# Token shift of the second norm by DMA instead of TensorE, its norm on GpSimd, in an eight-core transformer kernel

## The chip, the cores and the metric

The kernel runs on the 8 cores of one Trainium2 chip. Each core has five engines with a queue of their own: PE (TensorE, matmul), DVE (VectorE), ACT (ScalarE), POOL (GpSimd) and SP (SyncE, which here only issues DMAs). The metric is the device time in microseconds of the slowest core, as the median of several runs.

## The reference

The input is 16 sequences of 256 tokens with 128 features. It is normed, goes through a small decoder attention (s) and, on another branch, through two transformer layers; the answer joins them with a gate. One layer, cut to what matters:

```python
def shift_token(t):                       # the upper 64 features come from the token before
    t1, t2 = jnp.split(t, 2, axis=-1)
    t2 = jnp.pad(t2, ((0, 0), (1, 0), (0, 0)))[:, :-1]
    return jnp.concatenate([t1, t2], axis=-1)

def _layer(x, wqkv, qs, ksc, wo, lg, lb, w1, b1, w2, b2):
    h = shift_token(x)
    q, k, v = jnp.split(h @ wqkv, 3, axis=-1)        # 8 heads of 64
    q, k = l2norm(q) * qs, l2norm(k) * ksc
    q, k = rotary_xpos(q, k)
    x = x + local_attention(q, k, v) @ wo            # window of 64, looks one window back
    h = shift_token(x)
    mu = h.mean(-1, keepdims=True); var = h.var(-1, keepdims=True)
    h = (h - mu) / jnp.sqrt(var + 1e-05) * lg + lb
    a, g = jnp.split(h @ w1 + b1, 2, axis=-1)
    return x + (a * gelu(g)) @ w2 + b2

xn = layernorm(x)
s = decoder_attention(xn)
return x + s * silu(layer_1(layer_0(xn)))
```

## The kernel before

Each core takes two sequences, that is four blocks of 128 tokens on the partitions. Two layers over four blocks make eight tiles, numbered n = 0 to 7: tiles 0 to 3 are layer 0, tiles 4 to 7 layer 1; even tiles are the first half of a sequence, odd ones the second. Tile n + 4 needs the answer of tile n. All tiles are in flight together: nothing waits for a whole layer.

The work of a tile, by the names in the code: x_transpose and token_shift, three projections (q_project, k_project, v_project, each three matmuls of 512 columns from split weights), squares and their inverse roots, rotation of q and k (rope on DVE, sum and norm on POOL), q_transpose and k_transpose, scores, maxima, exps on ACT, p_transpose, apply_values, o_transpose, output, and x_add (L862), which adds the output to the residual and writes x_att. Then comes the second norm, on which the change works:

- shift (L1136 on): PE copies the first 64 features of x_att into a PSUM bank by a matmul with the identity (L1151), moves the other 64 down by one token with a shift matrix (L1153), and on odd tiles adds the last row of the tile before (L1156).
- ffn_stats (L868) on DVE: bn_stats over the 128 features in PSUM, then bn_aggr (L750); inverse_std (L444, L446) on POOL; ffn_norm (L753) on DVE from PSUM into hn.
- norm_transpose (L1169) on PE, norm_copy (L661) on ACT, then up (L1185), gelu (L674), hidden (L885), down (L1194) and ffn_add (L894).

Each engine runs its steps in a fixed order. The table ORDER gives each step and item a number, and in_order sorts an engine's steps by it; the numbers come from a planner outside the kernel. Every step waits on semaphores for its inputs and for free buffers, so a step that waits holds up all that stands behind it on its engine. SP loads the weights, then for each layer and sequence moves halves of v (v_mid), two DMAs of 64 rows each, SBUF to SBUF, then stores the answer in four DMAs. Of its loads 14 have 128 rows, and two (b1 and w2) have 114.

In the rows, the tile names are: x_att the residual after attention, hn the normed tile, ka, kb, qa, qb the rotated keys and queries, prob the exponentials, pT their transpose, x_res the residual after the FFN, gl the gelu, gate the answer. A (128x512) tile is 512 columns on each of 128 partitions.

Of the kernel before, what the change touches and what calls it, by code (L numbers as in the profile page):

```python
# [35 lines left out]
QK_SCALE = 8.0  # L36
EXP_SET = "natural_log_exp_and_others"
# [1297 lines left out]
```

## Time and profile before

| | us |
|---|---|
| median of 3 runs | 121.51 (121.49 to 121.52) |
| the profiled execution: its time | 122.14 |
| the profiled execution: its span on the slowest core | 120.4 |
| spans of the 8 cores | 118.9 to 120.4 |
| PE busy | 106.3 (88%) |
| ACT busy | 93.7 (78%) |
| DVE busy | 83.0 (69%) |
| POOL busy | 66.6 (55%) |
| DMA queues: mean share of 16 engines | 18.4% |

The span is the time from the first to the last instruction of one core; the execution's time has some 1.7 us more around it. TensorE's granted clock is the full 2.4 GHz on all cores, all through. Busy shares are means over the span: the first 9 us wait for weights, and the last 8 us are one tile's chain. The DMA queues are nearly empty from 25 us on, but for v_mid and the answer.

### The profile page before, as it was taken

Reading aid. Unit: us, or ns where it says so; the run is one execution under the profiler, and the core shown is the slowest. Engines: PE = TensorE matmul, PEld = TensorE weight load, DVE = VectorE, ACT = ScalarE, POOL = GpSimd, SP = SyncE. Lnnn points to the kernel's source line nnn. Section 1 sums busy time; section 2 is a strip of 40 time slices with the busy share of each in tenths; the row PEclk is TensorE's granted clock in tenths of the full one; section 3 lists DMA queues with packets and bytes.
Section 4 is the critical chain, followed back from the end, with each engine's and each line's share of the span. In section 5 each row is a group of like instructions: output and inputs, shape, how many; then the busy total and the mean of one; then the engine's idle time right before and its main releaser. Section 6 shows DMA issues by size and latency. Waiting matters only on the chain.

```text
span 120.4 us, 3324 instructions; the slowest of 8 cores (118.9 to 120.4 us)
## 1 busy us (share of the span) xinstructions
PE 106.3 (88%) x1134; PEld 86.9 (72%) x1134; DVE 83.0 (69%) x229; ACT 93.7 (78%) x251; POOL 66.6 (55%) x136
## 2 busy tenths in 40 slices
PE   6948999899997899899899999998989899899790
PEld 4625868578697689598678778877767778689570
DVE  1448999986597864589858935978694056474673
ACT  4137679869999799649989999979959989793450
POOL 0500988988874899654782893486398200341200
PEclk9999999999999999999999999999999999999999
DMA  4689986400000000300000030000000003000001
GB/s 64 165 254 342 308 273 172 111 3 0 5 3 0 5 0 0 89 5 0 0 0 3 19 77 0 5 0 0 0 5 0 0 5 89 3 5 25 21 1 44
DMA packets 3744, 6.33 MB, mean 53 GB/s; under 512 B 542, under 2 KB 1694, under 8 KB 3728
## 3 DMA queue, kind: packets, MB, share of 16 engines
q1 hardware_dynamic: 3728, 6.12, 18.4%
q8 instruction: 9, 0.15, 0.5%
q14 instruction: 7, 0.06, 0.2%
HBM read 4.79 MB, written 0.26 MB: 42 GB/s over the span
## 4 chain that ended last, share of the span: by engine, by line
PE 44%; POOL 16%; DVE 12%; ACT 10%; issue 9%; DMA 6%; SPq 1%; DVEq 1%; POOLq 1%; ACTq 0%
DMA wqkv_sb<-in_wqkv 6%; PE psum L1185 5%; PE psum L1095 5%; PE psum L1133 4%; PE psum L1116 4%; POOL qa L488 3%; PE psum L1124 2%; PE psum L1048 2%; PE psum L997 2%; PE psum L1040 2%; POOL qa L482 2%; POOL ka L495 2%; POOL rstd L446 2%; PE psum L1081 2%; PE psum L1005 2%
## 5 line engine op out<-in xcount | busy, mean ns | idle before, releaser
L637 ACT ACTIVATE prob<-psum,nmax 128x128 f32<-128x128 f32 x64 | 17.7, 380 | 1.6 <-DVE nmax L835 1.4
L1185 PE MATMUL psum<-hnT,w_sb 128*114 128x128 f32 (+1 forms) x96 | 14.5, 281 | 0.4 <-DVE hidT L885 0.2
L525 ACT ACT_TABLE_LOAD x10 | 12.8, 1283 | 0.9 <-PEq L1328 0.7
L997 PE MATMUL psum<-wqkv_hi,hT_hi 128*128 128x512 f32 x24 | 11.5, 479 | 2.2 <-issue 1.8
L1185 PEld LDWEIGHTS psum<-hnT,w_sb 128*114 128x114 f32 (+1 forms) x96 | 11.8, 177 | 1.9 <-issue 0.8
L495 POOL TENSOR_TENSOR ka<-ka,kb 128x512 f32<-128x512 f32 x8 | 10.2, 1275 | 4.6 <-DVE kb L828 4.6
L444 POOL TENSOR_SCALAR var_eps<-mean_var 128x1 f32<-128x1 f32 x12 | 2.8, 234 | 17.9 <-DVE mean_var L750 17.7
L482 POOL TENSOR_TENSOR qa<-qa,qb 128x512 f32<-128x512 f32 x8 | 10.2, 1274 | 3.8 <-DVE qb L819 3.8
L835 DVE TENSOR_REDUCE nmax<-psum 128x4 f32<-128x512 f32 x16 | 10.4, 684 | 2.2 <-PE psum L1086 2.2
L885 DVE SCALAR_TENSOR_TENSOR hidT<-psum,b_sb,gl 114x128 f32<-114x128 f32 (+1 forms) x24 | 8.1, 348 | 4.8 <-ACT gl L674 4.5
L674 ACT ACTIVATE gl<-psum,b_sb 114x128 f32<-114x128 f32 (+1 forms) x24 | 8.5, 366 | 3.1 <-PE psum L1185 2.3
L646 ACT ACTIVATE pT<-psum 128x512 f32<-128x512 f32 x16 | 9.3, 613 | 0.5 <-PE psum L1095 0.5
L1095 PE MATMUL psum<-ident,prob 128*128 128x128 f32 x64 | 9.5, 276 | 0.2 <-ACT prob L637 0.2
L1002 PE MATMUL psum<-wqkv_lo,hT_hi 128*128 128x512 f32 x24 | 9.6, 399 | 0.0
L964 PE MATMUL psum<-warm 128*128 128x256 bf16 x50 | 8.3, 319 | 1.2 <-DVE warm L729 1.2
L1117 PE MATMUL psum<-v_sb,pT 128*64 128x65 f32 x128 | 9.2, 225 | 0.0
L1133 PE MATMUL psum<-wo_sb,oT 128*128 128x128 f32 x64 | 8.7, 279 | 0.2 <-ACT oT L653 0.2
L501 POOL TENSOR_TENSOR ka<-ka,k_rnorm 128x512 f32<-128x512 f32 x8 | 8.3, 1043 | 0.7
L488 POOL TENSOR_TENSOR qa<-qa,q_rnorm 128x512 f32<-128x512 f32 x8 | 8.3, 1043 | 0.7
L454 POOL TENSOR_TENSOR wqkv_lo<-wqkv_sb,wqkv_hi 128x512 fp32r<-128x512 f32 x4 | 5.1, 1276 | 6.3 <-ACT wqkv_hi L547 6.3
L1095 PEld LDWEIGHTS psum<-ident,prob 128*128 128x128 f32 x64 | 7.3, 141 | 1.7 <-ACT prob L637 0.9
L1005 PE MATMUL psum<-wqkv_hi,hT_lo 128*128 128x512 f32 x21 | 8.4, 400 | 0.0
(132 smaller groups left out, 314.6 us busy)
## 6 DMA issues: line engine op xcount, KB each, us to landing
wqkv_sb<-in_wqkv SPq DMA_DIRECT2D x6, 256.0 KB, 10.8
v_mid<-v_sb SPq DMA_DIRECT2D x8, 130.0 KB, 2.3
w_sb<-in_w SPq DMA_DIRECT2D x1, 682.0 KB
wo_sb<-in_wo SPq DMA_DIRECT2D x1, 512.0 KB, 10.1
late_sb<-in_late SPq DMA_DIRECT2D x1, 450.5 KB, 9.6
decode_sb<-in_decode SPq DMA_DIRECT2D x1, 448.0 KB, 7.9
rotate_sb<-in_rotate SPq DMA_DIRECT2D x1, 384.0 KB, 7.1
w_sb<-in_w SPq DMA_DIRECT2D x1, 342.0 KB
```

The costliest lines, as they stand in the source:

```text
L482: pool.tensor_tensor(qa[:, n % 2], qa[:, n % 2], qb[:, n % 2], ALU.add).then_inc(q_summed, 1)
L488: pool.tensor_tensor(heads(qa[:, n % 2]), heads(qa[:, n % 2]), q_rnorm[:, n % NT, :].unsqueeze(2).broadcast_to([P, HEADS, DH]), ALU.mult). ...
L495: pool.tensor_tensor(ka[:, n % 2], ka[:, n % 2], kb[:, n % 2], ALU.add).then_inc(k_summed, 1)
L525: act.preload_act_table_set(name)
L637: ins = act.activation(prob[:, n % 2, e, j * P:(j + 1) * P], S[e][:, j * P:(j + 1) * P], ACT.Exp, bias=nmax[:, n % 2, e, j:j + 1])
L835: dve.tensor_reduce(nmax[:, n % 2, e, :], S[e].rearrange("p (j k) -> p j k", j=4), AXX, ALU.max, negate=True).then_inc(nmax_ready, 1)
L997: pe.matmul(bank, hi, wqkv_hi[:, l, i], start=True, stop=False)
L1002: last = pe.matmul(bank, hi, wqkv_lo[:, l, i], start=False, stop=n == 0)
L1005: last = pe.matmul(bank, lo, wqkv_hi[:, l, i], start=False, stop=True)
L1095: ins = pe.transpose(S[e][:, c * P:(c + 1) * P], prob[:, n % 2, e, c * P:(c + 1) * P], ident[:])
L1133: ins = pe.matmul(O[:, 0:D], oT[:, n % 2, c, :], wo_sb[:, l, c, :], start=c == 0, stop=c == NCH - 1)
L1185: ins = pe.matmul(bank[0:H, cols], w1_sb[:, l, f], hnT[:, n % 2], start=True, stop=True)
```

## The change

For tiles 0 to 5 (MOVED = TILES - 2 = 6) the shift matmuls are gone. SP moves 127 rows of the upper half of x_att (64 columns of 4 bytes, 256 B a row) one partition down into a new buffer x_moved, which has a slot for even and one for odd tiles; row 0 of the odd slot comes by a second DMA from the tile before, row 0 of the even slot is zero for good. DVE takes statistics of the halves apart: of the unmoved half right after x_add (half_stats), of the moved half when the DMA has landed (ffn_stats), and joins them. POOL norms the halves (row_norm). Tiles 6 and 7 keep the old way. All of ORDER is new; of it only the lines of the two new steps and of two that the prediction speaks of are shown.

```diff
+MOVED = TILES - 2
...
-        "q_square": [52, 102, 133, 186, 307, 359, 428, 473],
+        "q_square": [56, 97, 125, 185, 293, 346, 421, 467],
...
-        "exps_odd": [160, 202, 249, 342, 408, 468, 508, 547],
+        "exps_odd": [163, 199, 244, 339, 407, 469, 507, 552],
...
+        "row_norm": [246, 294, 359, 419, 491, 551],
+        "half_stats": [231, 286, 335, 408, 480, 531],
...
-        stats = sb("stats", [P, NT + TILES, 6])
+        stats = sb("stats", [P, NT + TILES, 12])
...
+        x_moved = sb("x_moved", [P, TPS, HALF])
...
+        row_moved = [sem(f"row_moved{t}") for t in range(TPS)]
...
-            for m in range(LAYERS * SEQS):
-
+            def values_middle(m):
...
+            def move_edge(n):
+
+
+                sp.wait_ge(x_done, n)
+                if n >= 2:
+                    sp.wait_ge(hn_ready, n - 1)
+                sp.dma_start(x_moved[0:1, 1, :], x_att[P - 1:P, n % NT - 1, HALF:D]).then_inc(row_moved[1], 16)
+
+            def move_rows(n):
+
+                sp.wait_ge(x_done, n + 1)
+                if n >= 2:
+                    sp.wait_ge(hn_ready, n - 1)
+                sp.dma_start(x_moved[1:P, n % TPS, :], x_att[0:P - 1, n % NT, HALF:D]).then_inc(row_moved[n % TPS], 16)
+
+            values_middle(0)
+            move_rows(0)
+            move_edge(1)
+            move_rows(1)
+            values_middle(1)
+            move_rows(2)
+            move_edge(3)
+            move_rows(3)
+            values_middle(2)
+            move_rows(4)
+            move_edge(5)
+            move_rows(5)
+            values_middle(3)
...
+            def row_norm(n):
+
+                pool.wait_ge(rstd_made, NT + n + 1)
+                if n >= 2:
+                    pool.wait_ge(hnT_ready, n - 1)
+                for cols, part in ((slice(0, HALF), x_att[:, n % NT, 0:HALF]), (slice(HALF, D), x_moved[:, n % TPS, :])):
+                    ins = pool.tensor_scalar(hn[:, n % 2, cols], part, mean_var[:, NT + n, 0:1],
+                                             rstd[:, NT + n:NT + n + 1], ALU.subtract, ALU.mult)
+                ins.then_inc(hn_ready, 1)
...
+            dve.memset(x_moved[0:1, 0, :], 0.0)
...
+                if l and t == 0:
+                    dve.wait_ge(row_moved[0], 16 * (u // TPS + 1))
                 if l:
-                    dve.wait_ge(shifted, n - NT + TPS - t)
+                    dve.wait_ge(row_moved[1], 32 * (u // TPS + 1))
                     dve.wait_ge(b2_added, n - NT + 1)
...
+            def half_stats(n):
+
+                dve.wait_ge(x_done, n + 1)
+                dve.bn_stats(stats[:, NT + n, 0:6], x_att[:, n % NT, 0:HALF])
+
             def ffn_stats(n):
 
-                dve.wait_ge(shifted, n + 1)
-                dve.bn_stats(stats[:, NT + n, :], ffn_banks(n)[0][:, 0:D])
-                variance(NT + n)
+                if n < MOVED:
+                    t = n % TPS
+                    dve.wait_ge(row_moved[t], (16, 32)[t] * (n // TPS + 1))
+                    dve.bn_stats(stats[:, NT + n, 6:12], x_moved[:, t, :])
+                    variance(NT + n, 12)
+                else:
+                    dve.wait_ge(shifted, n - MOVED + 1)
+                    dve.bn_stats(stats[:, NT + n, 0:6], ffn_banks(n)[0][:, 0:D])
+                    variance(NT + n)
...
-                elif n == TILES - 1:
+                else:
                     pe.wait_ge(hid_ready, NHC * (n - 1))
-                elif n:
-                    pe.wait_ge(hid_ready, NHC * n)
-                else:
-                    pe.wait_ge(late_loaded, 16)
-                    pe.wait_ge(dec_added, SEQS)
...
                     pe.wait_ge(ffn_done, n)
+                else:
+                    pe.wait_ge(dec_added, SEQS)
                 pe.transpose(ffn_banks(n)[1][:, 0:P], hn[:, n % 2], ident[:]).then_inc(hnT_ready, 1)
```

What moves in the order is seen at three places. The first is PE at tile 3, from the shift (L1151 to L1156) to the transpose of hn (L1169); L1048 is k_transpose, L1095 p_transpose, and L997 to L1005 a projection. Before:

```order
L1151 MATMUL psum<-x_att,ident 128x64
L1153 MATMUL psum<-x_att,late_sb 128x64
L1156 MATMUL psum<-x_att,late_sb 1x64
L1048 MATMUL psum<-ident,ka 128x128 x4
L1095 MATMUL psum<-ident,prob 128x128 x4
L997 MATMUL psum<-wqkv_hi,hT_hi 128x512
L1002 MATMUL psum<-wqkv_lo,hT_hi 128x512
L1005 MATMUL psum<-wqkv_hi,hT_lo 128x512
L1095 MATMUL psum<-ident,prob 128x128 x4
L1169 MATMUL psum<-ident,hn 128x128
```

After, PE at the same tile, from the row behind output to the transpose of hn (L1223 now; L1041 is x_transpose, L1097 q_transpose, L1152 p_transpose, L1105 k_transpose, L1054 to L1062 a projection):

```order
L1041 MATMUL psum<-ident,x_res 128x128
L1097 MATMUL psum<-ident,qa 128x128 x4
L1152 MATMUL psum<-ident,prob 128x128 x4
L1054 MATMUL psum<-wqkv_hi,hT_hi 128x512
L1059 MATMUL psum<-wqkv_lo,hT_hi 128x512
L1062 MATMUL psum<-wqkv_hi,hT_lo 128x512
L1054 MATMUL psum<-wqkv_hi,hT_hi 128x512
L1059 MATMUL psum<-wqkv_lo,hT_hi 128x512
L1062 MATMUL psum<-wqkv_hi,hT_lo 128x512
L1152 MATMUL psum<-ident,prob 128x128 x4
L1105 MATMUL psum<-ident,ka 128x128 x4
L1223 MATMUL psum<-ident,hn 128x128
```

The three shift matmuls are gone, and a second projection now stands ahead of the transpose of hn.

The second place is DVE at tile 2, from x_add (x_att) through the statistics of the second norm to the rotation of tile 5's keys (ka, kb). Before:

```order
L862 TENSOR_TENSOR x_att<-psum,xn 128x128
L779 TENSOR_TENSOR hT_lo<-psum,hT_hi 64x128 x2
L868 BN_STATS stats<-psum 128x6
L750 BN_AGGR mean_var<-stats 128x2
L753 TENSOR_SCALAR hn<-psum,mean_var,rstd 128x128
L827 TENSOR_TENSOR ka<-psum,rope_l 128x512
L828 TENSOR_TENSOR kb<-psum,rope_l 128x512
```

After, the same stretch of DVE:

```order
L908 TENSOR_TENSOR x_att<-psum,xn 128x128
L914 BN_STATS stats<-x_att 128x6
L823 TENSOR_TENSOR hT_lo<-psum,hT_hi 64x128 x2
L921 BN_STATS stats<-x_moved 128x6
L794 BN_AGGR mean_var<-stats 128x2
L871 TENSOR_TENSOR ka<-psum,rope_l 128x512
L872 TENSOR_TENSOR kb<-psum,rope_l 128x512
```

The norm itself has left DVE; the second statistics (L921) wait for the DMA, and the rotation stands behind them.

The third place is POOL at tile 4, around the last tile's q and k (q_sum of tile 7 writes qa from qa and qb; the four rows on newton and q_rnorm are q_inverse). Before:

```order
L488 TENSOR_TENSOR qa<-qa,q_rnorm 128x512
L444 TENSOR_SCALAR var_eps<-mean_var 128x1
L446 TENSOR_TENSOR rstd<-var_eps,minus_half 128x1
L482 TENSOR_TENSOR qa<-qa,qb 128x512
L461 TENSOR_TENSOR newton<-q_ssq_c,q_guess 128x8
L463 TENSOR_TENSOR newton<-newton,q_guess 128x8
L465 TENSOR_SCALAR newton<-newton 128x8
L467 TENSOR_TENSOR q_rnorm<-newton,q_guess 128x8
```

After, the same stretch of POOL:

```order
L521 TENSOR_TENSOR qa<-qa,q_rnorm 128x512
L515 TENSOR_TENSOR qa<-qa,qb 128x512
L477 TENSOR_SCALAR var_eps<-mean_var 128x1
L479 TENSOR_TENSOR rstd<-var_eps,minus_half 128x1
L544 TENSOR_SCALAR hn<-x_att,mean_var,rstd 128x64
L544 TENSOR_SCALAR hn<-x_moved,mean_var,rstd 128x64
L494 TENSOR_TENSOR newton<-q_ssq_c,q_guess 128x8
L496 TENSOR_TENSOR newton<-newton,q_guess 128x8
L498 TENSOR_SCALAR newton<-newton 128x8
L500 TENSOR_TENSOR q_rnorm<-newton,q_guess 128x8
```

The inverse deviation of tile 4 has moved behind q_sum of tile 7, with the two half norms after it, ahead of q_inverse.

## Rows read from the trace of the kernel before

**Rows 1.** The page, busy us, share of the span and instructions of each engine.

```profile
PE 106.3 (88%) x1134; PEld 86.9 (72%) x1134; DVE 83.0 (69%) x229; ACT 93.7 (78%) x251; POOL 66.6 (55%) x136
```

**Rows 2.** Busy us of each engine in two stretches; clock, DMA share, GB/s.

```profile
core 2: us, PE busy (x) PEld busy (x) DVE busy (x) ACT busy (x) POOL busy (x), PEclk, DMA share, GB/s
60.00:70.00 10.00, 9.54 (x121) 7.94 (x120) 7.65 (x18) 9.35 (x22) 6.86 (x16) 1.00 0.10 23
80.00:90.00 10.00, 8.38 (x102) 6.91 (x102) 7.87 (x21) 8.53 (x26) 6.92 (x16) 1.00 0.01 2
```

**Rows 3.** The page, the chain that ended last, share of the span by engine.

```profile
PE 44%; POOL 16%; DVE 12%; ACT 10%; issue 9%; DMA 6%; SPq 1%; DVEq 1%; POOLq 1%; ACTq 0%
```

**Rows 4.** PE in order of time (start, duration; idle before), tiles 2 and 3.

```profile
58.99 0.43 PE L1151 MATMUL psum<-x_att,ident 128*128 128x64 f32 x2 [0.38 <-DVE x_att L862]
...
59.46 0.47 PE L997 MATMUL psum<-wqkv_hi,hT_hi 128*128 128x512 f32 x1
...
74.16 0.27 PE L1169 MATMUL psum<-ident,hn 128*128 128x128 f32 x1
```

**Rows 5.** PE in order of time, the shift of tile 5 and what follows it.

```profile
101.62 0.33 PE L1151 MATMUL psum<-x_att,ident 128*128 128x64 f32 x2
...
102.31 0.44 PE L1095 MATMUL psum<-ident,prob 128*128 128x128 f32 x2
```

**Rows 6.** DVE and PE in order of time, tile 7 from x_att to hn.

```profile
109.44 0.29 DVE L862 TENSOR_TENSOR x_att<-psum,x_res 128x128 f32<-128x128 f32 x1 [0.26 <-PE psum L1133]
...
110.69 0.30 DVE L868 BATCH_NORM_STATS2 stats<-psum 128x6 f32<-128x128 f32 x1 [0.95 <-PE psum L1156]
...
112.24 0.41 DVE L753 TENSOR_SCALAR hn<-psum,mean_var,rstd 128x128 f32<-128x128 f32 x1
...
112.70 0.33 PE L1169 MATMUL psum<-ident,hn 128*128 128x128 f32 x1 [0.75 <-DVE hn L753]
```

**Rows 7.** Groups by line and shape: busy us, mean ns of one, idle before.

```profile
L510 POOL TENSOR_TENSOR x_res<-x_att,late_sb 128x128 f32<-128x128 f32 x8 | 3.2, 411 | 3.3 <-DVE x_att L862 3.3
L465 POOL TENSOR_SCALAR newton<-newton 128x8 f32<-128x8 f32 x16 | 3.1, 196 | 1.4
```

**Rows 8.** Issue to landing, us: v_mid's own (its tile), and out (the page).

```profile
DMA to landing us min/median/max: 2.2/2.3/4.5
out<-gate SPq DMA_DIRECT2D x4, 64.0 KB, 1.5
```

**Rows 9.** DMA packets: whole span; then q1 from 108 to 110, 48 to 53.

```profile
DMA packets 3744, 6.33 MB, mean 53 GB/s; under 512 B 542, under 2 KB 1694, under 8 KB 3728
q1 hardware_dynamic: 144, 0.07, 11.3%
q1 hardware_dynamic: 160, 0.27, 23.6%
```

**Rows 10.** PE in order of time, tile 4: a projection, four transposes, the next.

```profile
84.34 0.39 PE L997 MATMUL psum<-wqkv_hi,hT_hi 128*128 128x512 f32 x1
...
85.03 0.60 PE L1040 MATMUL psum<-ident,qa 128*128 128x128 f32 x4
...
85.47 0.38 PE L1095 MATMUL psum<-ident,prob 128*128 128x128 f32 x2
```

**Rows 11.** DVE in order of time, tile 2's x_att and the next rotation.

```profile
58.65 0.29 DVE L862 TENSOR_TENSOR x_att<-psum,xn 128x128 f32<-128x128 f32 x1
...
61.80 0.68 DVE L827 TENSOR_TENSOR ka<-psum,rope_l 128x512 f32<-128x512 f32 x1
```

**Rows 12.** ACT and POOL in order of time, tile 4.

```profile
82.58 2.17 ACT L637 ACTIVATE prob<-psum,nmax 128x128 f32<-128x128 f32 x8
...
84.69 0.22 POOL L444 TENSOR_SCALAR var_eps<-mean_var 128x1 f32<-128x1 f32 x1
...
85.00 0.57 POOL L446 TENSOR_TENSOR rstd<-var_eps,minus_half 128x1 f32<-128x1 f32 x1
```

**Rows 13.** ACT in order of time, ahead of the last table load.

```profile
104.81 0.46 ACT L661 ACTIVATE hnT<-psum,late_sb 128x128 f32<-128x128 f32 x1 [0.34 <-PE psum L1169]
105.28 1.28 ACT L525 ACT_TABLE_LOAD   x1
```

More of the change, by code:

```diff
@@ new lines @@
+        "apply_values": [190, 233, 291, 368, 424, 498, 526, 564],
+        "output": [215, 266, 325, 392, 458, 516, 542, 579],
+        "shift": [548, 586],
+        "norm_transpose": [249, 295, 364, 423, 496, 557, 566, 599],
+        "up": [255, 259, 264, 303, 307, 313, 370, 374, 382, 431, 433, 443, 522, 525, 537, 562, 569, 575, 577, 591,
+        596, 605, 607, 610],
+        "down": [272, 322, 389, 448, 550, 587, 613, 617],
+        "keep_busy_late": [589, 621, 622, 624],
+        "round_weights": [35, 46, 58, 227, 232, 237],
@@ new lines @@
+        603, 609, 612, 615],
+        "silu_tanh": [565, 597, 619, 626],
+        "in_stats": [10, 14, 78, 81],
+        "in_norm": [21, 26, 100, 107],
+        "hT_rest": [38, 57, 114, 139, 283, 338, 405, 460],
+        "tables": [53, 54, 150, 200],
+        "k_rope": [88, 122, 162, 224, 292, 348, 415, 488],
+        "k_sums": [72, 129, 173, 213, 315, 361, 420, 484],
+        "k_clip": [87, 138, 177, 217, 319, 383, 426, 487],
+        "q_sums": [76, 119, 167, 202, 311, 355, 434, 474],
+        "dec_bias": [85, 160],
@@ new lines @@
+        "q_clip": [86, 133, 172, 219, 314, 360, 441, 479],
+        "q_rope": [61, 110, 143, 206, 302, 366, 427, 470],
+        "dec_max": [104, 179],
+        "dec_inverse": [118, 218],
+        "dec_add": [134, 243],
+        "max_even": [154, 191, 234, 323, 390, 451, 497, 536],
+        "max_odd": [157, 192, 241, 331, 401, 456, 501, 539],
+        "x_add": [222, 274, 333, 399, 465, 521, 546, 584],
+        "ffn_stats": [238, 287, 344, 411, 482, 544, 555, 588],
+        "ffn_norm": [563, 595],
@@ new lines @@
+        "q_inverse": [96, 142, 188, 228, 330, 371, 462, 495],
+        "q_sum": [77, 132, 180, 214, 310, 376, 444, 475],
+        "q_norm": [113, 153, 193, 235, 336, 387, 466, 500],
+        "k_norm": [126, 165, 205, 270, 347, 403, 438, 514],
+        "add_b2": [254, 318, 362, 430, 518, 523, 549, 585],
+        "inverse_sums": [196, 247, 296, 372, 440, 505, 529, 568],
+        "norm_values": [197, 250, 300, 373, 442, 506, 532, 570],
+        "o_transpose": [203, 253, 305, 379, 446, 510, 535, 574],
```

150 lines of the change are left out of this document (56 added, 94 removed).

## Prediction

> **What bounds the kernel now.** I read first the page's busy times, then busy time by stretch, then the chain that ended last, then PE's and DVE's rows in order of time. PE is busy 88% of the span and ACT 78% [rows 1]; in the middle, where both layers overlap, both are nearly full: 9.54 and 9.35 of 10 us from 60 to 70 [rows 2]. The chain is 44% PE, and the rest changes between POOL, DVE and ACT [rows 3]. So no single engine bounds: PE is the fullest, but it follows the latencies of a static order, and a step that comes later than the order supposes stops the whole engine behind it.
>
> The shift is PE work on that row. At tile 2 PE idles 0.38 us for x_att and then spends 0.47 us on the shift (58.99 to 59.46) [rows 4] (tile 4 is alike); an odd tile has the edge matmul too: 0.69 us at tile 5 (101.62 to 102.31) [rows 5]. Ahead of the transpose of hn PE idles 0.75 us at tile 7 [rows 6], where nothing else is left to do, but not at tile 3 [rows 4], nor at 1 and 2: there other tiles' work covers the way to hn.
>
> **What it removes and adds.** Off PE for tiles 0 to 5: 3 x 0.47 + 3 x 0.69 = 3.5 us, and two waits of 0.38 (tiles 2 and 4), 4.2 us together [rows 4, 5]. Off DVE go six norms of 0.41 and six statistics of 0.30 [rows 6]; two half statistics come for each, of 0.30 at most, so DVE loses or gains little. On POOL come two half norms a tile: between 0.20 (128x8) and 0.41 (128x128) each [rows 7], I take 0.3, the middle, so 0.6 a tile. SP issues nine transfers more. The pair of v_mid for layer 1's first sequence now stands behind tile 3's move; its reader is applied two tiles later, which hides it (were it not hidden, PE would wait at apply_values). The wait for dec_added moves to the norm's transpose of tile 0, after a DVE step done by then: nothing. The edge row waits only for the tile before, and is sent early: nothing. x_add of layer 1 waits for moves of layer 0, long landed: nothing.
>
> **The new way from x_att to hn.** Today, at tile 7: x_att is written at 109.73, statistics start at 110.69, PE takes hn at 112.70 [rows 6]. That is 3.0 us, of which 2.0 from the statistics on. The new way is 0.1 to the queue, the landing, then those 2.0 less the DVE norm (0.4) plus two POOL halves (0.6), that is 2.2.
>
> The landing is the open price. The trace has two near rows: v_mid, SBUF to SBUF, 2.2 to 2.3 us once the loads are over (4.5 while they ran), and out, 1.5 us [rows 8]. But both have 64 or 128 rows; the new transfer has 127. How a transfer is split is seen in the packets. One out transfer of 128 rows is 144 packets on q1, and a v_mid pair of 2 x 64 rows is 160: each has 16 packets besides its rows, one for each engine [rows 9]. The whole run has 542 packets under 512 B [rows 9]: 114 are b1's rows of 48 B, 26 transfers of 64 or 128 rows end in 26 x 16 = 416, and 12 remain for the two loads of 114 rows (b1, w2), 6 each. So 114 = 6 x 19 rows went to 6 engines, the largest number up to 16 that divides them. 127 is a prime: one engine takes all.
>
> The Trainium skill (DMA: Bandwidth & Descriptors, Why a DMA increments its semaphore by 16 and not by 1) states that rule, and names 127 partitions as a case on one engine. The trace agrees for 114 rows; no run shown has 127. By the page the landing is the long one below; without it the v_mid row's 2.3 would stand.
>
> The time for 127 packets in one queue: out's 144 packets took 11.3% of 16 engines over 2 us, 25 ns each; with 256 B instead of 512, between half of that and all of it, 1.6 to 3.2 us [rows 9]. What does not go with the rows: out's 1.5 less its nine packets an engine (0.2) is 1.3; v_mid's 2.3 less its share (23.6% of 16 x 5 us over 160 packets is 118 ns, five packets an engine, 0.6) is 1.7 [rows 8, 9]. So 2.9 to 4.9; I take 1.7 + 1.8 = 3.5, as the fixed part of the same kind of transfer and a packet nearer the half. x_att to hn is then 0.1 + 3.5 + 2.2 = 5.8 us, not 3.0.
>
> **What covers it.** I put PE's new order beside durations of today: a projection 0.69 (84.34 to 85.03), four transposes 0.44 (85.03 to 85.47) [rows 10]. At tile 3 the new order has, between output and the norm's transpose, one transpose of x, eight of prob, four each of q and k and two projections: 0.1 + 4 x 0.44 + 2 x 0.69 = 3.2 us. Tile 1 has about 4.1, tile 2 about 4.0, and the x transposes' copies on ACT put some 0.5 us more into these. x_att ends some 0.5 us after the output. The covers fit a way of about 4 us, so a landing of about 2.
>
> By tile, in us on the end:
> - Tile 0: ACT's exponentials and table load hold this FFN anyway: +0.2.
> - Tile 1: 5.8 against a cover of 4.1: PE waits 1.7 where it waited for nothing; 0.7 of shift is gone. Part of the rest, 0.1, falls on later waits: +0.9.
> - Tile 2: 5.8 against 4.5 (the order waits for POOL's q there): 1.3, less 0.85 for shift and wait: +0.4. DVE is held too: its statistics wait for the landing with k_rope of tile 5 behind, which today starts 2.9 us after x_att's end (58.94 to 61.80) [rows 11], and would start at 0.1 + 3.5 + 0.45 = 4.0. That 1.1 us lies beside PE's own wait.
> - Tile 3: 5.8 against 3.2: 2.6, less 0.7; but it moves into the stretch from 80 to 90, where PE has 1.6 us idle today [rows 2], and takes those: +0.3.
> - Tile 4: the last tile's q_square goes ahead of exps_odd5: half of 2.17 us, 1.1, earlier [rows 12]; the shift and its wait are gone, 0.85. Against that POOL gets the inverse deviation (0.22 + 0.57 with gaps: 0.87) and two halves (0.6) in between q_sum and q_inverse, and waits some 0.5 for the landing, 2.0 in all on the chain to the last k [rows 12]: 0.0.
> - Tile 5 and the end: shift5 leaves PE's row between output6 and the last transposes; its norm is done long before, so the table load that follows at 105.28 today, after a wait of 0.34 and 0.46 of norm_copy [rows 13], comes 0.8 earlier; o_copy7 gets norm_copy6 ahead of it, 0.4: -0.4.
>
> Sum: 0.2 + 0.9 + 0.4 + 0.3 + 0.0 - 0.4 = **+1.4 us**. The profiled execution took 122.14 us (span 120.4 and 1.7 around it), so 123.5 there; it lies 0.63 above the median, so 121.51 + 1.4 = **122.9 us**.
>
> **The rivals.**
> - **The landing is as short as v_mid's** (not slower). If 127 rows spread over many engines, or short packets overlap, 2.3 us: hn comes after 4.6. Tile 1 then waits 0.5 and saves 0.7 (-0.2), tile 2 waits 0.1 (-0.75), tile 3 waits 1.2, hidden, and saves 0.4, tile 0 nothing, tile 4 does not wait on POOL (-0.5), the end -0.4: -2.2, 119.3 us. Between 2.3 and 3.5 us the sum goes by 3.0 us for each us of landing; it decides at 3.0 us. For it: the rows of both shown transfers [rows 8], and covers that fit 2 us. Against it: the six end packets [rows 9].
> - **A short packet costs what a 512 B one does**: landing 4.9, 1.4 more, at 3.0 for each us: +1.4 + 4.2, 127.1 us. Against it: end packets and short rows are in the 25 ns mean already.
> - **A wash**: a landing near 3.0, all shortfalls cancelled by what PE gives back: 121.5 us.
>
> **How the numbers follow.** Forecast 0.49, its own range 121.8 to 124.6 (landing 3.1 to 4.0); the long packet 0.12; the wash 0.09; the short landing 0.30. About 0.2% (0.24 us) is what a measurement of this kernel can tell from no change. So slower 0.49 + 0.12 = 0.61, same 0.09, faster 0.30. The range reaches into both rivals: from 119.2 (about 0.12 left out below) to 125.2 (0.08 above).
>
> **What would show it.** In the profile after: x_moved's time from issue to landing near 3.5 us, and end packets that are fewer than 16 for these transfers; DVE idle ahead of the statistics on x_moved at tiles 1 to 3; PE idle ahead of the norm's transpose at the same tiles, 1 us or more each, and POOL's var_eps waiting for DVE there; shift gone from PE for tiles 0 to 5; ACT's last table load earlier against the last output. Wrong would be: a landing of 2.3 us or less, or these waits there and the time still shorter, since PE then had more slack than its busy share tells.

## The result: 9% slower, and the profile after

The changed kernel takes **132.78 us** (median of 4 runs, 132.43 to 132.89) against 121.52 beside it: ratio 1.0918, 95% interval 1.0888 to 1.0948. That is 11.3 us more. The prediction, 122.9 us with a range of 119.2 to 125.2, had the sign and was 9.9 us too low.

The page of the profiled execution (132.7 us, span 130.9): busy times of the engines, granted clock in 40 slices, DMA packets, chain by engine and by line.

```profile
PE 110.2 (84%) x1104; PEld 88.0 (67%) x1104; DVE 82.0 (63%) x230; ACT 93.7 (72%) x251; POOL 73.6 (56%) x148
...
PEclk9999999999999689999999998569999999999999
...
DMA packets 4608, 6.52 MB, mean 50 GB/s; under 512 B 1406, under 2 KB 2558, under 8 KB 4592
...
PE 42%; DMA 19%; DVE 10%; POOL 9%; ACT 9%; issue 7%; SPq 2%; POOLq 1%; DVEq 0%; ACTq 0%
DMA x_moved<-x_att 13%; PE psum L1239 8%; DMA decode_sb<-in_decode 6%; PE psum L1190 4%; POOL hn L544 3%; PE psum L1173 3%; PE psum L1181 3%; ACT prob L680 3%; PE psum L1138 3%; PE psum L1248 2%; PE psum L1054 2%; PE psum L1126 2%; POOL rstd L479 2%; PE psum L1059 2%; DVE nmax L879 1%
```

PE has 30 matmuls fewer than in [rows 1] and yet more busy time. The clock row, full throughout the middle before, has two dips. And the chain [rows 3] has a new member, the landing of x_moved, 13% of the span. The same in stretches of the slowest core, columns as in [rows 2]:

```profile
40.00:50.00 10.00, 7.66 (x46) 6.74 (x46) 3.98 (x12) 5.82 (x13) 8.70 (x14) 0.83 0.00 0
...
60.00:70.00 10.00, 7.97 (x75) 6.33 (x76) 6.93 (x18) 8.26 (x25) 7.30 (x17) 1.00 0.02 6
...
80.00:90.00 10.00, 8.19 (x91) 7.01 (x91) 5.20 (x13) 3.91 (x8) 6.26 (x11) 0.66 0.01 2
```

From 60 to 70 PE falls from 9.54 us to 7.97 at full clock; from 80 to 90 the clock is 0.66 and ACT, 8.53 before, is busy 3.91. Where PE stops is seen in its rows at the hn transposes of tiles 0 to 3 (start, duration, idle before), which answer to [rows 4, 6]:

```profile
43.00 0.33 PE L1223 MATMUL psum<-ident,hn 128*128 128x128 f32 x1 [2.31 <-POOL hn L544]
...
55.57 0.33 PE L1223 MATMUL psum<-ident,hn 128*128 128x128 f32 x1 [1.69 <-POOL hn L544]
...
67.44 0.50 PE L1054 MATMUL psum<-wqkv_hi,hT_hi 128*128 128x512 f32 x1 [1.25 <-DVE kb L872]
...
68.36 0.33 PE L1223 MATMUL psum<-ident,hn 128*128 128x128 f32 x1
...
81.79 0.48 PE L1223 MATMUL psum<-ident,hn 128*128 128x128 f32 x1 [3.13 <-POOL hn L544]
...
84.13 2.05 PE L1239 MATMUL psum<-hnT,w_sb 128*114 128x128 f32 x8
```

At tile 2 PE takes hn without a wait, but one projection (L1054) earlier it has waited 1.25 us for DVE's kb, the rotation of tile 5's keys. The last row is the up step behind the longest gap: eight matmuls in 2.05 us, where they take 1.13 at full clock (in the kernel with filling matmuls, below). The landings, as pieces of the chain (start, length), and POOL's half norms (min/median/max ns), which answer to [rows 8] and [rows 7]:

```profile
36.65 3.50 DMA x_moved<-x_att
...
62.07 3.46 DMA x_moved<-x_att
```

```profile
L544 POOL TENSOR_SCALAR hn<-x_att,mean_var,rstd x6: 593/594/601, 41.8 to 112.4; 128x64 f32<-128x64 f32 x6
L544 POOL TENSOR_SCALAR hn<-x_moved,mean_var,rstd x6: 577/579/592, 42.3 to 112.9; 128x64 f32<-128x64 f32 x6
```

The landing is 3.5 us, as predicted; a half norm is 0.59 and 0.58 us, twice the 0.3 supposed. DVE at tile 2, where k_rope stands behind the statistics [rows 11]:

```profile
62.07 0.23 DVE L914 BATCH_NORM_STATS2 stats<-x_att 128x6 f32<-128x64 f32 x1
...
65.55 0.23 DVE L921 BATCH_NORM_STATS2 stats<-x_moved 128x6 f32<-128x64 f32 x1 [2.47 <-DMA x_moved<-x_att]
...
66.09 0.69 DVE L871 TENSOR_TENSOR ka<-psum,rope_l 128x512 f32<-128x512 f32 x1
66.70 0.68 DVE L872 TENSOR_TENSOR kb<-psum,rope_l 128x512 f32<-128x512 f32 x1
```

So PE's 1.25 us at tile 2 are the landing too, by way of DVE's queue: kb ends at 67.38 and the projection starts at 67.44.

From these starts comes the table that carries the rest: us from one tile's x_att to the next, and from x_att's start to PE's hn transpose ("way").

| kernel | 0 to 1 | 1 to 2 | 2 to 3 | 3 to 4 | 4 to 5 | 5 to 6 | 6 to 7 | sum | way, tiles 0 to 4 |
|---|---|---|---|---|---|---|---|---|---|
| before | 10.3 | 11.2 | 11.2 | 12.8 | 11.7 | 7.4 | 7.6 | 72.3 | 3.6 3.3 3.3 4.3 4.8 |
| changed | 12.6 | 12.8 | 13.4 | 17.4 | 11.7 | 6.9 | 8.7 | 83.6 | 6.7 6.6 6.6 6.6 6.6 |

Counted from tile 0's x_att, the changed kernel is 11.4 us behind at tile 7's, 10.7 of them already at tile 4's (56.2 against 45.5).

### The profile page after: what moved, and what is told of

Same layout as the page of the kernel before. It is cut to its first block, busy times and chain, and to the rows that moved or that the text cites. A ratio compares the mean times of both kernels' runs of the same rounds, so it can differ in the third digit from the quotient of the medians.

```text
span 130.9 us, 3289 instructions; the slowest of 8 cores (128.0 to 130.9 us)
## 1 busy us (share of the span) xinstructions
PE 110.2 (84%) x1104; PEld 88.0 (67%) x1104; DVE 82.0 (63%) x230; ACT 93.7 (72%) x251; POOL 73.6 (56%) x148
## 2 busy tenths in 40 slices
DMA packets 4608, 6.52 MB, mean 50 GB/s; under 512 B 1406, under 2 KB 2558, under 8 KB 4592
## 4 chain that ended last, share of the span: by engine, by line
PE 42%; DMA 19%; DVE 10%; POOL 9%; ACT 9%; issue 7%; SPq 2%; POOLq 1%; DVEq 0%; ACTq 0%
DMA x_moved<-x_att 13%; PE psum L1239 8%; DMA decode_sb<-in_decode 6%; PE psum L1190 4%; POOL hn L544 3%; PE psum L1173 3%; PE psum L1181 3%; ACT prob L680 3%; PE psum L1138 3%; PE psum L1248 2%; PE psum L1054 2%; PE psum L1126 2%; POOL rstd L479 2%; PE psum L1059 2%; DVE nmax L879 1%
## 5 line engine op out<-in xcount | busy, mean ns | idle before, releaser
L1239 PE MATMUL psum<-hnT,w_sb 128*114 128x128 f32 (+1 forms) x96 | 15.4, 300 | 0.9 <-ACT hnT L704 0.7
L1239 PEld LDWEIGHTS psum<-hnT,w_sb 128*114 128x114 f32 (+1 forms) x96 | 13.0, 195 | 2.6 <-ACT hnT L704 1.5
L1054 PE MATMUL psum<-wqkv_hi,hT_hi 128*128 128x512 f32 x24 | 11.4, 474 | 2.5 <-DVE kb L872 1.2
L568 ACT ACT_TABLE_LOAD x10 | 12.8, 1283 | 0.9 <-PEq L1382 0.7
L1174 PE MATMUL psum<-v_sb,pT 128*64 128x65 f32 x128 | 10.0, 236 | 0.0
L1152 PE MATMUL psum<-ident,prob 128*128 128x128 f32 x64 | 9.5, 277 | 0.5 <-ACT prob L680 0.5
L704 ACT ACTIVATE hnT<-psum,late_sb 128x128 f32<-128x128 f32 x8 | 3.7, 463 | 7.7 <-PE psum L1223 7.7
L1223 PE MATMUL psum<-ident,hn 128*128 128x128 f32 x8 | 2.7, 340 | 7.4 <-POOL hn L544 7.3
L1143 PE MATMUL psum<-kT,qT 64*64 64x128 f32 x128 | 8.9, 281 | 0.0
L1174 PEld LDWEIGHTS psum<-v_sb,pT 128*64 128x64 f32 x128 | 8.9, 149 | 0.0
```

The source lines that it names most:

```text
L568: act.preload_act_table_set(name)
L1054: pe.matmul(bank, hi, wqkv_hi[:, l, i], start=True, stop=False)
L1152: ins = pe.transpose(S[e][:, c * P:(c + 1) * P], prob[:, n % 2, e, c * P:(c + 1) * P], ident[:])
L1174: ins = pe.matmul(o[WIN:P], w[:, WIN:P], v_sb[:, u, h, :], start=True, stop=True)
L1239: ins = pe.matmul(bank[0:H, cols], w1_sb[:, l, f], hnT[:, n % 2], start=True, stop=True)
```

## The experiments

Twelve kernels ran, each with the kernel before beside it (121.55 to 121.65 us in these comparisons).

**1. The order with the old way.** All of the changed ORDER, with PE's shift and DVE's norm as before; tile 0's statistics and inverse deviation stand 6.5 and 3 numbers later. Two of its lines:

```diff
-        "shift": [223, 278, 339, 403, 466, 545, 553, 587],
+        "shift": [243.5, 274.5, 333.5, 399.5, 465.5, 543.5, 548, 586],
-        "ffn_norm": [237, 290, 348, 414, 484, 555, 571, 598],
+        "ffn_norm": [246, 294, 359, 419, 491, 551, 563, 595],
...
```

> The changed kernel's order with the way of the kernel before: every tile's shift is again two or three matmuls on PE and its norm one instruction of DVE, at the places in the order where the changed kernel has x_att's rows moved and the norm on POOL; nothing else differs. Theory 1 (the longer way from x_att to hn, not the order, costs the 11.3 us): the PE gaps ahead of the hn transposes (7.3 us over 4) go, the granted clock is 1.00 all through, and the time is that of the kernel before or up to 2 us more, 121 to 124. Theory 2 (the order, worked out for other durations, is itself bad): 128 or more, with idle time at other lines. Where between 124 and 128 it ends gives the shares of the two.

Measured 127.44 us, +5.9 (ratio 1.0473, 1.0428 to 1.0518): between the two. The signs that theory 1 names didn't come either: PE still waits 1.6 us ahead of tile 0's hn transpose, and on three of the eight cores the clock fell once (0.986). The order isn't free with a shift on PE. The largest part lies at tile 0, whose shift stands at 243.5, behind the decoder's last sum, for which PE waits 0.8 us: from its x_att to tile 1's it is 12.8 us on the slowest core, 10.3 before. What that means shows only beside experiments 2, 9 and 10.

**2. The old order with the new way.** The changed kernel on ORDER of the kernel before, with two lines added to it, and shift and norm on DVE left for tiles 6 and 7 only:

```diff
+        "row_norm": [237, 290, 348, 414, 484, 555],
+        "half_stats": [219.5, 276.5, 335.5, 396.5, 463.5, 521.5],
```

> The changed kernel's way (move, half statistics, half norms on POOL) in the order of the kernel before: norms on POOL at the old norms' places, half statistics right behind x_add, all else as before. Theory 1 (the new order gives the landing cover, so without it the loss is larger): PE waits 2.5 to 3 us ahead of the hn transposes of tiles 0 to 4, the clock falls after most of them, 133 to 137. Theory 2 (the new order is the cause of about half the loss, as it costs 5.9 us with the old way): 125 to 130.

Measured **147.22 us**, +25.7 (1.2098, 1.2052 to 1.2144), above even theory 1. PE's waits by line (total, times, longest) and the clock:

```profile
PE psum L1223 <- POOL hn L544: 14.4, 6, 4.7
...
PEclk9999999999995697557996599999998799999999
```

So the new order is no culprit: with the long way it saves 14.4 us (147.22 to 132.78). It moves work between x_att and the hn transpose, and still not enough.

**3. A landing on 16 engines.** The move of 127 rows in two:

```diff
-                sp.dma_start(x_moved[1:P, n % TPS, :], x_att[0:P - 1, n % NT, HALF:D]).then_inc(row_moved[n % TPS], 16)
+                for a, b in ((0, 112), (112, P - 1)):
+                    sp.dma_start(x_moved[a + 1:b + 1, n % TPS, :],
+                                 x_att[a:b, n % NT, HALF:D]).then_inc(row_moved[n % TPS], 16)
```

> The changed kernel with each move of 127 rows cut into one of 112 rows and one of 15. Theory 1 (one DMA engine carries all 127 rows, and the landing of 3.5 us is on the path): the first part lands like v_mid's 64 rows, in about 2.3 us, the second is issued 0.6 us behind it, so both are there after about 2.9 us; 0.6 us less in each of tiles 0 to 5, 3 to 4 us in all, and more if PE's shorter gap keeps the granted clock up: 126 to 130. Rival (the landing's length has another cause, or isn't on the path): the landing stays at 3.5 us or the time at 132 to 133.5, the second issue of 0.6 us being lost.

Measured 130.14 us (1.0689, 1.0645 to 1.0733), 2.6 less than the changed kernel, inside theory 1. On all cores DVE's statistics on x_moved start 1.0 us sooner after x_att at tiles 1 to 3 (2.8 to 2.9 instead of 3.7 to 3.8), but not at tile 0 (3.9 to 4.4 instead of 3.8 to 3.9; on the slowest core the chain has a landing of 3.21 us there). The page's landings (KB each, median us) and packets:

```profile
x_moved<-x_att SPq DMA_DIRECT2D x6, 28.0 KB, 1.8
x_moved<-x_att SPq DMA_DIRECT2D x6, 3.8 KB, 2.0
...
DMA packets 4788, 6.52 MB, mean 51 GB/s; under 512 B 1586, under 2 KB 2738, under 8 KB 4772
```

A move of 127 rows is 128 packets under 512 B (670 in experiment 12, which has one such move, against 542 before), so one end packet, one engine. The two parts have 30 packets more in each of six moves (1586 less 1406), 16 + 15 end packets in place of 1. The Trainium skill (DMA: Bandwidth & Descriptors, Why a DMA increments its semaphore by 16 and not by 1) states the rule that the prediction weighed, the largest number of engines up to 16 that divides the rows. The end packets, 1 for 127 rows and 31 for 112 and 15 together, agree with it; the landings are 3.5, 1.8 and 2.0 us.

**4. The half norms on DVE.** row_norm taken from POOL's steps (first pair) and put among DVE's (second), at the same numbers:

```diff
-                    "row_norm": row_norm, "add_b2": add_b2}):
+                    "add_b2": add_b2}):
...
-                    "x_add": x_add, "half_stats": half_stats, "ffn_stats": ffn_stats,
+                    "x_add": x_add, "half_stats": half_stats, "row_norm": row_norm, "ffn_stats": ffn_stats,
```

> The changed kernel with the two half norms on DVE in place of POOL, at the same places in the order. Theory 1 (the way from x_att to hn is on the path, and POOL's 1.17 us for the two halves is a part of it): two halves on DVE take 0.2 to 0.3 us each, so the way is some 0.6 to 0.8 us shorter in each of six tiles and the time 127 to 129.5, more if the clock stays up. Rival (the halves on POOL are covered, or DVE's queue is as late as POOL's): 132 to 133.5.

Measured 136.06 us, 3.3 *more* (1.1188, 1.1148 to 1.1227): both theories miss. DVE's queue at tile 2:

```profile
66.59 0.21 DVE L784 BATCH_NORM_AGGREGATE mean_var<-stats 128x2 f32<-128x12 f32 x1
66.83 0.69 DVE L861 TENSOR_TENSOR ka<-psum,rope_l 128x512 f32<-128x512 f32 x1
67.44 0.68 DVE L862 TENSOR_TENSOR kb<-psum,rope_l 128x512 f32<-128x512 f32 x1
68.04 0.68 DVE L836 TENSOR_REDUCE q_ssq<-q_sq 128x8 f32<-128x512 f32 x1
68.63 0.91 DVE L924 TENSOR_SCALAR hn<-x_att,mean_var,rstd 128x64 f32<-128x64 f32 x1
69.45 0.30 DVE L924 TENSOR_SCALAR hn<-x_moved,mean_var,rstd 128x64 f32<-128x64 f32 x1
```

A half costs 0.30 us on DVE, half of POOL's, but it stands in the order behind three instructions, 0.6 us apart, that the wait for the landing has pushed together. From the aggregate to hn it is 3.2 us here (66.59 to 69.75), 2.5 with POOL (65.85 to 68.31 in the changed kernel), whose queue is free; the way of tiles 1 to 3 grew to 7.0 us and more, and every core's clock fell in two to four places (0.936 to 0.961). It shows where DVE was late, not what POOL's price is; experiments 7, 10 and 11 do that.

**5. Keeping PE busy.** 8, 6 and 12 matmuls on zeros ahead of the hn transposes of tiles 0, 1 and 3:

```diff
+            def fill_wait(i):
+                n = FILLED[i]
+                pe.wait_ge(*((ffn_done, n) if n else (dec_added, SEQS)))
+                pe.matmul(ffn_banks(n)[1][:, 0:512], warm[:, 0:P], warm[:], start=True, stop=True)
```

> The changed kernel with 8, 6 and 12 matmuls of 512 bf16 columns on zeros (some 0.21 us each, results not used) put on PE ahead of the hn transposes of tiles 0, 1 and 3, where PE idles 2.3, 1.7 and 3.1 us. Theory 1 (what PE's idling costs is, besides the gap itself, the granted clock that falls to half behind it): the clock stays at 1.00 in all stretches and the time falls by what cores of the changed kernel with and without the second fall differ by (128.0 against 130.9 us: 2.9) and by 1 to 2 us for the first: 128 to 130. Rival (the clock's fall is an effect that costs nothing, as other engines are the bound there): the clock at 1.00 and the time unchanged or longer, 132.5 to 134.

Measured 130.07 us (1.0685, 1.0642 to 1.0728), 2.7 less, just above the upper end of theory 1. First PE at tile 3 with the filling, then two cores of the changed kernel (span, mean clock):

```profile
78.31 2.75 PE L1034 MATMUL psum<-warm 128*128 128x512 bf16 x12
81.58 0.33 PE L1231 MATMUL psum<-ident,hn 128*128 128x128 f32 x1 [0.53 <-POOL hn L546]
...
82.92 1.13 PE L1247 MATMUL psum<-hnT,w_sb 128*114 128x128 f32 x8
```

```profile
core 2: 128.0 us, clock 0.987
core 3: 130.9 us, clock 0.961
```

hn comes no earlier, since the fill does no useful work; yet the stretch from tile 3's x_att to tile 4's falls from 17.4 to 14.7 us. In the changed kernel the clock fell to 0.5, that is 1.2 of 2.4 GHz, behind gaps of 2.3 and 3.1 us; core 2, which had only the first fall, is 2.9 us shorter than core 3, which had both. On cores 2 and 4, whose clock stayed at tile 3, that stretch is 14.7 us in the changed kernel too. And over its four executions the cores with a mean clock of 0.999 or 1.000 have spans of 126.5 to 127.9 us, those with 0.961 of 130.6 to 131.1: the clock's price shows without any filling. The Trainium skill (TensorE: Matmul & The Clock Gate, HAM oscillation) describes this pattern, a PE that waits for a DMA and starts what follows at half its clock. These rows agree.

**6. Both repairs together**, the edits of 3 and 5.

> The moves cut into 112 and 15 rows together with the 26 filling matmuls. Each alone took 2.6 to 2.7 us off. If the shorter landing and the kept clock are two separate parts of the loss: 127 to 128. If the shorter landing gained only by having fewer falls of the clock (so that both are the same part): 129 to 130.5.

Measured 130.55 us (1.0732, 1.0700 to 1.0764), no better than either: as a time it says that they don't add. The cores tell more: where the clock stayed (0.997 to 1.000) the spans are 125.7 to 127.1 us, less than the 127.3 to 128.1 of experiment 5; on cores 2, 3 and 6 it fell at tile 0 in spite of the filling, which there waits 1.4 to 2.3 us for the decoder's last sum itself (128.1 to 129.2). The slowest core makes the time. So whether the parts are separate is inconclusive from the time.

**7. No landing.** Moves and their waits out, statistics and half norms read x_att, so the token shift of the second norm is left out for tiles 0 to 5:

```diff
-                    dve.bn_stats(stats[:, NT + n, 6:12], x_moved[:, t, :])
+                    dve.bn_stats(stats[:, NT + n, 6:12], x_att[:, n % NT, HALF:D])
...
-                for cols, part in ((slice(0, HALF), x_att[:, n % NT, 0:HALF]), (slice(HALF, D), x_moved[:, n % TPS, :])):
+                for cols, part in ((slice(0, HALF), x_att[:, n % NT, 0:HALF]), (slice(HALF, D), x_att[:, n % NT, HALF:D])):
```

> The changed kernel without its moves: both halves of the statistics and of the norm read x_att itself, so the second half isn't shifted (the token shift ahead of the second norm is left out), and nothing waits for a landing; order, POOL's two half norms and PE's work are those of the changed kernel. The landing takes 3.5 us of the 6.6 us from x_att to PE's hn transpose. Theory 1 (the landing causes the loss, and the order costs only because it was laid out for it): the way falls to 3 to 4.5 us, PE's gaps and the falls of the clock go, 121 to 124. Theory 2 (the order and POOL's halves cost the larger part by themselves): 125 to 129, PE waiting for other things.

Measured **124.03 us** (1.0202, 1.0172 to 1.0232). The landings cost 8.75 us of the 11.3; 2.5 stay without them. The clock is 0.997 or more on every core.

**8. Tile 5 alone, in the old order**, where the way is 10.0 us long:

```diff
-        "shift": [223, 278, 339, 403, 466, 545, 553, 587],
+        "shift": [223, 278, 339, 403, 466, 553, 587],
+        "half_stats": [521.5],
```

> The kernel before, with tile 5 alone moved by DMA and normed in two halves (on DVE), in the old order. From x_att to its hn transpose it has 10.0 us before, so a landing of 3.5 us is covered. Theory (the landing costs only where the order has no cover; PE's saved shift of 0.69 us counts, since PE is the bound there): 120.6 to 121.3. Rival (two more DVE instructions, or the wait for the landing in DVE's queue, cost what PE gains): 121.4 to 122.5.

Measured 121.66 us (1.0025, 0.9992 to 1.0057): no difference, as the rival has it, but not for its reason. Nobody waits for the landing; PE's rows, to be read beside [rows 5]:

```profile
100.66 1.06 PE L1156 MATMUL psum<-wo_sb,oT 128*128 128x128 f32 x8
102.00 0.66 PE L1118 MATMUL psum<-ident,prob 128*128 128x128 f32 x4 [0.28 <-ACT prob L646]
103.11 0.66 PE L1118 MATMUL psum<-ident,prob 128*128 128x128 f32 x4 [0.45 <-ACT prob L646]
```

The shift's 0.69 us are gone, and PE waits 0.28 and 0.45 us for ACT's exponentials in their place (before: only 0.21 ahead of the second four). Tile 7's x_att comes 72.2 us after tile 0's, as before.

**9. No shift at all, old order**, the ceiling of what a free move could give there; for tiles 0 to 5, and in the norm alike:

```diff
-                dve.bn_stats(stats[:, NT + n, :], ffn_banks(n)[0][:, 0:D])
+                dve.bn_stats(stats[:, NT + n, :], x_att[:, n % NT, :])
```

> The kernel before with the token shift of tiles 0 to 5 left out: their statistics and norms read x_att itself on DVE, PE's shift matmuls of these tiles are gone, and nothing is put in their place. It is the ceiling of what a free move could bring in this order. The prediction's first term (PE is the bound, so the 4.2 us of shift matmuls come off the time): 117.2 to 118. Rival (PE's saved time turns into waits for ACT and DVE, as with tile 5 alone, where 0.69 us gave nothing): 119.5 to 121.5.

Measured **122.94 us**, 1.4 *slower* than before (1.0104, 1.0058 to 1.0150), outside both. In three of its six executions the clock fell once on some core (123.53 to 123.97 us), in the other three on none (122.30 to 122.35). In the profiled one it fell on cores 1, 3 and 6; on core 6, the slowest, between 9 and 15 us, ahead of all that the edit touches.

So without a fall the kernel is still 0.7 us slower than before. But it isn't the clean ceiling that I meant. The norm reads x_att in SBUF now, no longer a PSUM bank, and on every core it takes some 1.1 us at tiles 1 and 2 (0.41 before, [rows 6]); core 6, tiles 1 and 3:

```profile
50.89 1.11 DVE L754 TENSOR_SCALAR hn<-x_att,mean_var,rstd 128x128 f32<-128x128 f32 x1
...
75.25 0.35 DVE L754 TENSOR_SCALAR hn<-x_att,mean_var,rstd 128x128 f32<-128x128 f32 x1 [0.48 <-POOL rstd L447]
```

Behind these two norms the stretch to the next x_att grows by 0.5 and 0.7 us. At tiles 3, 4 and 5 the norm takes 0.35 us and PE's shift is gone, and the stretches are 12.8, 11.7 and 7.5 us, as before; only tile 0's is shorter, by 0.3 to 0.4. So at these four tiles PE's shift and waits are worth at most 0.4 us in the old order; what they are worth at tiles 1 and 2 this run doesn't show.

**10. No shift, new order**, norm in one DVE instruction (the edit of 9 on the changed ORDER; here the norms take 0.34 to 0.43 us):

> The same in the changed kernel's order, with its norms as one instruction on DVE at the places of POOL's half norms; again no shift for tiles 0 to 5. Against the kernel without moves but with POOL's halves (124.0 us) it shows what the halves cost, against the old order without shift what the order itself costs. If the order causes the 2.5 us that were left without the landing: 123 to 124.5. If POOL's halves cause them: 119 to 121.5.

Measured **121.89 us** (1.0028, 1.0010 to 1.0046), a little above the band named for POOL's halves and well under that for the order. Beside experiment 7 this leaves 2.1 us (124.03 less 121.89) for POOL's halves and the second statistics, and 0.3 for the order, less what the missing shift gives back in it.

**11. One half norm left out:**

```diff
-                for cols, part in ((slice(0, HALF), x_att[:, n % NT, 0:HALF]), (slice(HALF, D), x_moved[:, n % TPS, :])):
+                for cols, part in ((slice(HALF, D), x_moved[:, n % TPS, :]),):
```

> The changed kernel with the first of POOL's two half norms left out (the first half of hn stays zero for tiles 0 to 5); moves, order and all waits remain. The way from x_att to the hn transpose is 0.59 us shorter, 6.0 instead of 6.6. By the landing's measure (8.75 us for six landings of 3.5 us) a way shorter by 0.59 us in six tiles gives 1.5 us: 131 to 131.6. If POOL's halves are covered: 132.5 to 133. If the clock's falls hang on the length of the gap: 128.5 to 130.5.

Measured 130.30 us (1.0728, 1.0691 to 1.0766), 2.5 less than the changed kernel for 0.59 us in each of six tiles: the third case, more than the landing's mean rate. POOL's price is on the path; the 2.5 us hold a part of the clock's price, as its cores have mean clocks of 0.973 to 0.987 against 0.961 to 0.987.

**12. Tile 2 alone, in the old order**, half norms on DVE:

```diff
-        "shift": [223, 278, 339, 403, 466, 545, 553, 587],
+        "shift": [223, 278, 403, 466, 545, 553, 587],
+        "half_stats": [335.5],
```

> The kernel before with tile 2 alone moved by DMA (one move of 127 rows, half norms on DVE), in the old order, where tile 2 has 3.3 us from x_att to its hn transpose. The prediction's term for tile 2 was 0.4 us: 121.9. By what the changed way costs in the old order (17.6 instead of 11.2 us from tile 2's x_att to tile 3's): 3 us of wait and more behind it, with a fall of the clock, 125 to 128.

Measured 126.98 us (1.0447, 1.0418 to 1.0475): **5.4 us for one uncovered move.** (The prediction's 0.4 counted the new order's cover, which is not here.) DVE, then PE:

```profile
61.17 0.23 DVE L883 BATCH_NORM_STATS2 stats<-x_moved 128x6 f32<-128x64 f32 x1 [2.78 <-DMA x_moved<-x_att]
...
62.68 1.02 DVE L761 TENSOR_SCALAR hn<-x_att,mean_var,rstd 128x64 f32<-128x64 f32 x1 [1.00 <-POOL rstd L453]
```

```profile
64.13 0.47 PE L1192 MATMUL psum<-ident,hn 128*128 128x128 f32 x1 [3.35 <-DVE hn L761]
64.34 0.77 PE L1020 MATMUL psum<-wqkv_hi,hT_hi 128*128 128x512 f32 x1
```

PE waits 3.35 us, and the projection behind it takes 0.77 instead of 0.47, at the lower clock. Tile 3's x_att comes 16.1 to 17.5 us after tile 2's instead of 11.2, and next to nothing of that is given back later. Two prices ride on the wait: in this kernel's other executions cores whose clock stayed at 1.000 have spans of only 122.4 to 123.1 us, and the first half norm took 1.02 us, the one of tile 5 in experiment 8 0.31.

The main runs side by side, in us:

| | old order | new order |
|---|---|---|
| shift on PE, norm on DVE | 121.55 | 127.44 |
| shift left out, norm on DVE | 122.94 | 121.89 |
| no move, halves on POOL | | 124.03 |
| the move by DMA, halves on POOL | 147.22 | 132.78 |

## Why the prediction was wrong, step by step

Read down the right column from its second row, the 11.3 us are, but for 0.1, 0.3 (order, and no shift) + 2.1 (halves) + 8.75 (landing). Experiment 5 takes 2.7 us off by keeping the clock. The sum of +1.4 was 8.2 us of losses (0.2, 1.7, 1.3, 2.6, 2.0, 0.4) less 6.7 us of relief, up to rounding. The losses without the clock's part, 2.1 + 8.75 - 2.7, are 8.2 too; that is luck, since they lie at other tiles than forecast. Where they lie shows in us from x_att to x_att, slowest core of each run:

| kernel | 0 to 1 | 1 to 2 | 2 to 3 | 3 to 4 | 4 to 7 |
|---|---|---|---|---|---|
| before | 10.3 | 11.2 | 11.2 | 12.8 | 26.7 |
| no shift, new order (10) | 9.0 | 11.6 | 12.0 | 12.6 | 26.5 |
| no move, halves on POOL (7) | 9.9 | 11.8 | 12.8 | 12.5 | 27.2 |
| changed | 12.6 | 12.8 | 13.4 | 17.4 | 27.4 |

The landing (last row less the one above) costs 2.7, 1.0, 0.6 and 4.9 us at tiles 0 to 3, and nothing to speak of behind them.

- **The landing: right.** 3.5 us on one engine, from the count of end packets; DVE waits 0.95 to 2.47 us for it at four tiles, and k_rope of tile 5 starts 4.0 us after x_att, as worked out.
- **POOL's half norms at 0.3 us: mis-sized.** They measured 0.59 and 0.58, 1.17 a tile instead of 0.6, above the upper bound of 0.41 taken from a larger instruction. The way was 6.4 us from x_att's end (36.62 to 43.00), not 5.8.
- **PE's waits ahead of hn: right at tile 1, too small at 0 and 3, by another way at 2.** Forecast 0.2, 1.7, 1.3 and 2.6 us for tiles 0 to 3; measured 2.31, 1.69, none and 3.13. "ACT's exponentials and table load hold this FFN anyway" was wrong for tile 0: PE's order had nothing left ahead of hn. At tile 2 PE waited its 1.25 us for kb, the rotation that the landing held up in DVE's queue; the prediction named this ("DVE is held too") and priced it at nothing beside PE's own wait. Of the 2.2 us by which the stretch behind tile 2 grew, the table gives 0.6 to the landing; 0.8 are there without a shift already, and 0.8 come with the halves.
- **The relief: the step that failed.** I took 0.7 to 0.85 us a tile off for PE's lost shift and waits, 1.1 for an earlier q_square and 0.8 at the end, 5.0 in all, and 1.6 for idle time that would take up tile 3's wait. Experiment 10 has all of the 5.0 to win, and it wins nothing (+0.3); 8 has tile 5's part (+0.1), and the four tiles of 9 that can be read win 0.4 at most. PE's busy share of 88% was not a bound: what leaves PE turns into waits. PE's waits for ACT sum to 2.0 us before and to 4.7 in experiment 10. At the end, ACT's last table load does come earlier, 3.7 us ahead of tile 7's output matmuls instead of 3.0, but from tile 5's x_att to tile 7's it is 15.7 us, 15.0 before. The prediction said that "no single engine bounds" and then credited PE's work as if it did. One other reading stays open. Beside experiment 1 the missing shift is worth some 5.5 us in the new order (127.44 to 121.89), so one can also say that the new order costs what the missing shift gives back in it; that cost is a term that the sum doesn't have. Either way the zero of the sum lay 5 us too low.
- **The idle time at tile 3: it took up nothing.** The sum let 1.6 us of PE's idle time swallow as much of tile 3's wait. On cores 2 and 4, whose clock stayed there, PE's wait is 3.1 us, in experiment 7 0.83, 2.2 to 2.3 less; the stretch behind it is 14.7 us against 12.5, 2.2 more. All of the added wait arrives.
- **The clock: missed.** Nothing in the sum has a fall of PE's clock behind a gap. It cost some 2.7 us, what filling gave back, on top of the gaps.
- **The slope against the landing: near in size, partly by luck.** "3.0 us for each us of landing" measured 8.75 for 3.5 (2.5 a us, an average from no landing on) in experiment 7; without the 2.7 of the clock, which the forecast's line doesn't have, it is 1.7. The zero was wrong in any case: the line, drawn on from 119.3 at 2.3 us to no landing at all, gives 112.4, and the time is 124.0. (Two small slips in the working: by its own slope the range for landings of 3.1 to 4.0 us is 121.7 to 124.4, not 121.8 to 124.6, and in the short landing tile 3's 4.6 against 3.2 leaves 1.4, not 1.2. Neither matters here.)
- **The rivals.** The wash needed a landing near 3.0 and is out by 11.3 us. The short landing, 119.3 us at 2.3, is refuted from both sides: the landing is long, and with none at all the time is 124.0. The long packet named the right direction, with a landing of 4.9 us that didn't occur.

Together: 5.3 us of relief that isn't there (5.0, and the 0.3 of experiment 10), 2.7 of clock and 1.6 of idle time that took up nothing make 9.6 of the 9.9 us missed. With the shift simply left out neither order was faster than before (the old one with two slow norms), so there was nothing for this change to win in the new order, and no version here beats the kernel before.

## What to carry to other kernels

Before costing a replacement, ask what the time would be if the replaced work cost nothing; here a kernel with the shift left out took 121.9 us in the new order and 122.9 in the old, against 121.55, so PE's 4.2 us were not there to be had. See that such a kernel leaves out nothing else and adds nothing: in the old order the norm, reading another buffer, came out 0.7 us longer at two tiles. A latency added to a static order is charged to the engine that stands behind it, and where that engine is PE, gaps of 2.2 to 3.4 us were on most cores here paid again as a lower clock on the work that follows. Move rows in counts that split over the DMA engines: 127 rows landed in 3.5 us, 112 and 15 in 1.8 and 2.0.

## What the runs showed that I had not expected

- A POOL tensor_scalar on 128x64 with two per-row scalars takes 0.58 to 0.60 us, more than its tensor_tensor on 128x128 (0.41 [rows 7]).
- On DVE such a half takes 0.30 us, from SBUF to SBUF; but the one at 68.63 in experiment 4 took 0.91 and ended at 69.54, when POOL's addition on 128x512 (68.20 to 69.48) did, and the one at 62.68 in experiment 12 took 1.02, to 63.70, beside a POOL product that ended at 63.65. In experiment 9 (core 0) the norms on 128x128 at tiles 1 and 2 took 1.10 and 1.05 us, to 49.70 and 61.52, beside POOL instructions on 128x512 that ended at 49.63 and 61.44; the others took 0.34 and 0.35. The Trainium skill (SBUF — State Buffer, SBUF: two separate sides) states that a DVE instruction in a two-port mode and a GpSimd instruction share a pair of SBUF ports as an exclusive lock, held for the whole instruction by the one that starts first. The four ends fit it; that it is the cause is not shown, since no run here takes POOL's instruction away.
- PE's gap of 1.69 us at tile 1 left the clock at 1.00 on the slowest core, those of 2.31 and 3.13 us did not. But the gaps are alike on all eight cores (2.23 to 2.32 us at tile 0, 3.05 to 3.13 at tile 3), and core 7 kept its clock at tile 0, cores 2 and 4 theirs at tile 3: the gap's length alone doesn't decide. At tile 3 not every core fell equally: 80 to 90 reads 1.00 on core 2, 0.83 on core 1, 0.66 on core 3, and the spans follow (128.0, 129.6, 130.9 us). So one program has several times, and the slowest core takes the worst.
- One row of 256 B, the edge, shows as 32 packets: tile 5's move and edge have 160 (702 under 512 B less 542), of which the move has 128.
